# When the absolute sums of the W_proj pieces are queued in the first fc stage of a recurrent block with a ternary-weight feed-forward layer

**Profile.** The page is one execution under the profiler, slowest core; times in us unless marked ns, Lnnn a source line. Parts: engine busy times, 40 slices in busy tenths (PEclk is TensorE's granted clock), DMA queues, the critical chain, the costliest instruction groups (busy, mean ns, idle before and its releaser), DMA issues.

```text
span 1350.4 us, 18567 instructions; the slowest of 8 cores (1344.9 to 1350.4 us)
## 1 busy us (share of the span) xinstructions
PE 1246.4 (92%) x6260; PEld 526.2 (39%) x6260; DVE 841.3 (62%) x1508; ACT 755.1 (56%) x1165; POOL 23.2 (2%) x44
## 2 busy tenths in 40 slices
PE   2755677999999999999999999999999999999998
PEld 0212233444444444444444434444444434444443
DVE  3688667866557836676557836675557835675333
ACT  3688797854557363863467273864467264851310
POOL 2000001200000000000000000000000000000000
PEclk8877899989999999999999999999999999999999
DMA  9953865622000210012000210022000200000001
GB/s 209 288 189 108 245 208 172 195 63 71 1 1 25 63 39 1 8 47 71 0 1 24 69 34 1 9 58 60 1 1 24 78 25 1 9 32 24 1 24 39
DMA packets 32782, 85.13 MB, mean 63 GB/s; under 512 B 4016, under 2 KB 4016, under 8 KB 32688
## 3 DMA queue, kind: packets, MB, share of 16 engines
q1 hardware_dynamic: 26928, 67.16, 16.8%
q0 software_dynamic: 5760, 16.78, 5.0%
HBM read 71.34 MB, written 16.78 MB: 65 GB/s over the span
## 4 chain that ended last, share of the span: by engine, by line
PE 77%; ACT 10%; issue 5%; DVE 4%; DMA 3%; SPq 0%; ACTq 0%; DVEq 0%; POOL 0%; POOLq 0%
PE yp L589 30%; PE gp L466 28%; PE gp L345 13%; PE pS L493 2%; DMA wp_f<-wp 1%; ACT gp L357 1%; ACT qi L661 1%; PE pS L269 1%; ACT gp L363 1%; ACT stx L661 1%; ACT wp_f L638 1%; ACT stq L219 1%; ACT t_a L367 1%; PE pS L242 1%; DMA lam_pp<-lam 1%
## 5 line engine op out<-in xcount | busy, mean ns | idle before, releaser
L466 PE MATMUL gp<-ln,wfc_f 128*128 128x512 bf16 x2048 | 460.7, 382 | 3.0 <-DVE wfc_f L667 3.0
L589 PE MATMUL yp<-g_f,wp_f 128*128 128x512 bf16 x2048 | 454.9, 380 | 0.5 <-DVE tmp L605 0.5
L476 ACT ACTIVATE g_f<-gp 128x512 bf16<-128x512 f32 x256 | 152.3, 597 | 343.3 <-PE gp L466 337.5
L466 PEld LDWEIGHTS gp<-ln,wfc_f 128*128 128x128 fp8e4 x2048 | 194.9, 98 | 264.9 <-issue 44.2
L589 PEld LDWEIGHTS yp<-g_f,wp_f 128*128 128x128 fp8e4 x2048 | 198.2, 98 | 252.7 <-issue 18.4
L482 DVE TENSOR_TENSOR gsq_f<-g_f 128x512 bf16<-128x512 bf16 x256 | 108.7, 425 | 236.7 <-ACT g_f L476 219.5
L345 PE MATMUL gp<-ln,wr_q 128*128 128x512 bf16 x512 | 126.3, 390 | 18.7 <-ACT t_a L367 6.6
L345 PE MATMUL gp<-ln,wi_q 128*128 128x512 bf16 x512 | 122.8, 383 | 5.3 <-DVE t_q L388 4.4
L510 DVE TENSOR_SCALAR g_f<-g_f,lnw_pp 128x512 bf16<-128x512 bf16 x256 | 87.0, 348 | 18.5 <-PE pS L493 18.5
L357 ACT ACTIVATE gp<-gp 128x1024 f32<-128x1024 f32 x64 | 64.5, 1008 | 52.6 <-PE gp L345 52.4
L219 ACT ACTIVATE stq<-xb 128x512 bf16<-128x512 f32 x128 | 79.0, 618 | 7.1 <-DVE xb L411 4.9
(11 more groups left out here) (157 smaller groups left out, 1066.0 us busy)
## 6 DMA issues: line engine op xcount, KB each, us to landing
wp_f<-wp SPq DMA_DIRECT2D x32, 512.0 KB, 6.3
y<-xb SPq DMA_DIRECT2D x64, 256.0 KB, 3.0
xb<-x SPq DMA_DIRECT2D x48, 256.0 KB, 4.1
ln<-wp POOLq DMA_DIRECT2D x10, 512.0 KB, 4.9
wp_f<-wp POOLq DMA_DIRECT2D x9, 512.0 KB, 5.9
xb<-x SPq DMA_DIRECT2D x8, 512.0 KB, 7.3
wfc_f<-wfc SPq DMA_DIRECT2D x8, 512.0 KB, 19.5
g_f<-wfc SPq DMA_DIRECT2D x8, 512.0 KB, 18.7
```

The costliest lines, as they stand in the source:

```text
L466: fn = lambda E, d=d: E.matmul(bank(h % 4), wfc_q[:, h * D + d * 128:h * D + (d + 1) * 128], ch(ln[k % 2], d), start=(d == 0), stop=(d == ...
L476: gelu_tok[(k, h)] = p.op("scalar", lambda E: E.activation(ch(g_sb, h), bank(h % 4), AF.Gelu))
L589: fn = lambda E, kh=kh: E.matmul(pY[b][:, :], wp_q[:, (d * NH + kh) * 128:(d * NH + kh + 1) * 128], ch(g_sb, kh), start=(kh == 0), stop=(k ...
```

**Old kernel.**

- time, median of 3 runs: 1350.52 us (1350.01 to 1352.36)
- profiled execution, its own time: 1351.9 us
- span of the profiled core, the slowest of 8: 1350.4 us (the others from 1344.9 us)
- busy: TensorE, VectorE, ScalarE: 1246.4 us (92%), 841.3 us (62%), 755.1 us (56%)
- granted TensorE clock, mean: 0.97
- DMA over the span: 85.13 MB, 63 GB/s

**Reference program.**

```python
x = x + _L0_attn_ref(_layernorm(x, axis=-1), W_r, W_i, lambd)      # x: (16, 2048, 1024) f32
x = x + _L0_ffn_ref(_layernorm(x, axis=-1), W_fc, ln_w, ln_b, W_proj)

def _L0_attn_ref(x, W_r, W_i, lambd):
    r = sigmoid(einsum('btd,ed->bte', x, W_r)); i = sigmoid(einsum('btd,ed->bte', x, W_i))
    log_a = 8.0 * r * log_sigmoid(lambd)
    a = exp(log_a); b = sqrt(maximum(1.0 - exp(2.0 * log_a), 0.0)) * (i * x)
    ...                                       # h_t = a_t * h_(t-1) + b_t along t

def absmean(W):                               # ternary weights, one scale for the whole matrix
    gamma = mean(abs(W)) + 1e-6
    return sign(W / gamma) * minimum(round(abs(W / gamma)), 1.0)

def _L0_ffn_ref(x, W_fc, ln_w, ln_b, W_proj): # W_fc: (4096, 1024), W_proj: (1024, 4096)
    h = gelu(einsum('btd,hd->bth', x, absmean(W_fc)), approximate=False)
    h = layernorm(h, ln_w, ln_b)
    return einsum('bth,dh->btd', h, absmean(W_proj))
```

**Patch.** The step at which each load is requested is noted (`wp_step`). A sum is queued once four steps have passed since that request, and at most two are queued in a step; none in step 20, and in step 30 all that are left and have been requested in step 29 or before. Which engine takes which sum, and where it is written, is decided by the same code as before.

```diff
@@ -742,7 +742,8 @@
     tok_inv_fc = total_to_inv(0, 0)
 
 
-    wp_in, wp_abs = {}, {}
+    wp_in, wp_abs, wp_step = {}, {}, {}
+    step_0 = 0
     p_order = [int(z[1]) for z in FC_PLACE if z[0] == "P"]
     wp_seq = [(8 + n, p_order[n % 8]) for n in range(24)] + [(i, i) for i in p_order]
     p_done = {}
@@ -754,6 +755,7 @@
             i, s = wp_seq[wp_next]
             p.wait("sync", p_done.pop(s))
             wp_in[i] = p.dma(place(f"P{s}"), WP[i, :, :], f"d_P{s}")
+            wp_step[wp_next] = step_0
             wp_next += 1
 
     wp_n = 0
@@ -793,7 +795,8 @@
     fc_next = 4
 
     def feed0_gelu(h):
-        nonlocal fc_next
+        nonlocal fc_next, step_0
+        step_0 = h
         while fc_next < min(NH, 4 + -(-3 * (h + 1) // 2)):
             fc_quant(fc_next)
             fc_next += 1
@@ -802,8 +805,10 @@
         if h == 16:
             ln_first[(1, 0)] = [fc_a["L0"]]
             ln_first[(1, 1)] = [fc_a["L1"]]
-        while wp_n < NH and wp_n in wp_in_order() and h >= 5 + 0.72 * wp_n and not (h == 20 and wp_n % 4 != 3):
+        todo = 0 if h == 20 else NH if h == 30 else 2
+        while todo and wp_n in wp_step and wp_step[wp_n] + (1 if h == 30 else 4) <= h:
             wp_abs_next(h)
+            todo -= 1
         if h == 30:
             p.wait("tensor", *[wp_abs[i] for i, s in wp_seq])
             tok_inv_p.append(total_to_inv(NH, 2))
```

**Estimate beforehand.** ScalarE's waits in the first block's first fc stage were taken as the bound, transfers as second limit. 9.5 us of waits removed, less 1.0 and 2.0, gave 6.5 us gained: 1344.0 us, range 1339.0 to 1349.0.

**After the run.** Change in run time: -0.16%.

The change makes the kernel 0.16% faster: 1349.28 us against 1350.93 us, medians of 20 runs each, taken side by side; the ratio is 0.9984, 95% interval 0.9977 to 0.9990. By this ratio about 2.2 us were gained where 6.5 were forecast (the medians of 20 lie 1.65 us apart). The ratio leaves out two of the 20 executions of each kernel, slow ones of over 1550 us (in those of the changed kernel the cores of one die were granted a clock of 0.80 to 0.83).

What follows compares the result with a forecast made beforehand.

Steps and rivals of the forecast that it cites:

- At most 7.6 + 1.9 = 9.5 us goes: First fc stage, first block, steps 9 to 12: upper limit of ScalarE waits removed, for late pieces (7.6) and VectorE (1.9).
- The 2.7 us before sum 5 in step 9: ScalarE's wait for piece 5, counted within the 7.6 us; the piece would be summed in step 11 instead of 9.
- The 1.9 us behind VectorE in step 12: One ScalarE wait in steps 9 to 12, counted as removable; VectorE was said to have absolute sums of late pieces queued.
- 7.6 us: Steps 9 to 12: total of two ScalarE waits before absolute sums whose 512 KB piece has not landed.
- 9.5 - 1.0 - 2.0 = 6.5 us: Net gain in the first fc stage: waits removed, less one sum ahead of the end, less waits that come back.
- The wait before sum 8 in step 11: ScalarE's 5.0 us wait for piece 8, to go because the piece is summed in step 14 instead of 11.
- 2 us of waits that come back between steps 15 and 24: Allowance of 2 us for returning waits, since transfers are the second limit and full from 150 to 180 us.
- the transfers can move forward by some microseconds: Transfers have 4.1 us free between 140 and 150 us, so can move forward, but not by all of 9.5 us.
- One sum more ahead of the end, 1.06 us: Loss of 1.06 us: the last absolute sum moves from step 28 to 27, ahead of the gelu ending the stage.
- the last steps are bound by TensorE: End of the first fc stage: TensorE's 6.5 us of waits bind the last steps and mostly stay.
- The other side named in the prediction, two VectorE sums in step 4 holding back the squares: Strongest counter-case: these and two sums per step in 14 to 18 only move waits; 1351.5 us, chance slower 0.06.

**Why the prediction was wrong, and what the change did.**

**What the measured outcome comes from.** The kernel is 2.2 us (0.16%) faster, not 6.5, because about two thirds of what the change removed came back as other waits, the largest of which had for the most part been hidden under one that was removed. In the mean of 8 cores 6.3 us of waits of ScalarE for W_proj pieces went, and 3.2 us came back at once as a wait of the gelu of step 9 for TensorE, 1.1 us more as a wait for x in step 14. This main cause was tested by one edit made in both orders: with the fc group of step 9 queued on TensorE ahead of the matmuls that need the square of step 7, the 3.2 us were gone on all 8 cores and the stage went from 84.4 to 82.3 us. The new order then ran at 0.9974 (0.9963 to 0.9984) of the kernel before instead of 0.9984 (0.9977 to 0.9990), while the old order with the same edit ran at 1.0004, that is, the same. The two intervals of the new order overlap, so that the wait is what the edit shows beyond doubt, and its worth in time less so. The change for the most part uncovered TensorE's lateness, which the wait for a piece had hidden; about 1.0 of the 3.2 us is an estimate of what it added to it.

**"At most 7.6 + 1.9 = 9.5 us goes": this step failed, in three ways.**

- The 2.7 us before sum 5 in step 9 (2.3 in the mean of 8 cores) were counted as gain. But the matmuls of the gelu behind that sum were done only about when the piece landed: in the mean 0.2 us before it, from 2.4 us before to 0.9 us after. After the change the gelu of step 9 started 21.8 us after the first one, just as before, although the 1.04 us of the sum no longer stood ahead of it either: the sum had run while TensorE was late, and now takes its time in step 11. So in this step 2.3 us of waiting went and 3.2 came. The list of waits names the producer that came last, not the one that came second, and the prediction never asked when group 9, the fc matmuls of step 9, was done. The trace of before had the answer: TensorE idle for 2.96 us before the sums of squares, then 4.53 us for groups 9 and 10.
- The 1.9 us behind VectorE in step 12 were taken for a wait behind absolute sums of late pieces. It is a wait for the quantization that frees place G3 for the gelu of step 12: ScalarE's half of piece 22, VectorE's second half of piece 22, VectorE's first half of piece 23, then the gelu. None of these is an absolute sum. It was 1.9 us before and 1.6 us after, on all cores, so that 0.3 us went where 1.9 were counted.
- 7.6 us was the sum of the one profiled core, the slowest. The mean of the 8 cores is 6.3 us.

In the terms of the forecast's sum, 9.5 - 1.0 - 2.0 = 6.5 us, the means of 8 cores are: 6.3 + 0.3 us went, 3.2 + 0.3 us came back at once as waits for TensorE in steps 9 to 11, 1.1 us came back before x, and the late steps gained 0.4 us instead of losing 1.0. That leaves 2.4 us. The wait before sum 8 in step 11, 4.0 us in the mean, was the part that the prediction had right: it went, and no wait for that piece came back in step 14.

**"2 us of waits that come back between steps 15 and 24": about half, and at another place.** 1.1 us came back, before step 15, as a wait for the block of x, whose request stood behind six W_proj pieces. With the three last of these requested behind it, that wait was gone on all cores, no sum waited instead in steps 15 and 16, and the kernel ran at 0.9971 (0.9960 to 0.9982). That the transfers can move forward by some microseconds was not borne out by the change alone: they did so on the core that the prediction had read, but in the mean of 8 cores the last piece landed 0.9 us later, counted from the first gelu, though it was requested 1.1 us earlier. It cost little, 0.3 and 0.9 us of waiting on two cores in step 25.

**"One sum more ahead of the end, 1.06 us": not seen as a loss.** The waits of the late steps fell from 6.7 to 6.3 us although the last sum moved ahead of the gelu of step 27. ScalarE had stood 2.3 us before TensorE in step 25 of the old order, and now stands there for 0.2 us, the sums filling the time; 1.2 us more of waiting for TensorE stand before the gelus of steps 28 and 29. That the last steps are bound by TensorE was right.

**The other side named in the prediction, two VectorE sums in step 4 holding back the squares, was a real mechanism, and smaller than the hidden lateness.** TensorE's idle time before the sums of squares rose from 2.96 to 3.62 us on the core compared. With three VectorE sums cut from 1024 to 8 columns it fell to 2.56 us and the wait of the gelu of step 9 from 3.2 to 1.55 us in the mean, and the changed kernel ran at 0.9974 (0.9963 to 0.9985); the same cut in the old order gave 0.9998 (0.9988 to 1.0007).

**What stays open.** How much of the difference between 82.3 us (group 9 moved) and 84.4 us of stage is fixed and how much is the granted clock of the single execution. With group 9 moved, TensorE kept its full clock in this stretch on all 8 cores, so the two come together there. Whether both cures, group 9 and the request of x, add up was not tried. Nor is it known why the last pieces landed later on six of the 8 cores.

**What to carry to other kernels.**

Before a wait is counted as gain, find out when everything else that the same instruction and the ones behind it need was done; the gain is the distance to the second latest, and here it was 0 of 2.3 us in one step. Look at all cores before a wait or a transfer is read: on the core read first the transfers had moved forward, on six of the other seven they ended later. On an engine that takes its instructions in order, ask what stands behind the wait and what stands behind the same producer in the other engines' queues. And where requests share one queue, moving the consumer forward makes the place of each request count: look for small, early-needed loads behind large, late-needed ones.

**What the runs showed of the hardware.**

TensorE's clock made the same idle time cost different amounts. In two kernels TensorE idled for 3.62 us before the sums of squares of step 8. With the x request moved, on core 0, the granted clock stayed at 1.00 (2.4 GHz) behind it, and the gelu waited 1.67 us:

```profile
137.17 0.39 PE L493 MATMUL pS<-g_f,ones_bf 128*32 128x512 bf16 x2 [3.62 <-DVE gsq_f L482]
```

```profile
138.00:140.00 2.00, 2.00 (x10) 0.92 (x10) 1.69 (x4) 0.33 (x2) 0.00 (x0) 1.00 0.80 168
```

In the changed kernel, on core 5, it was 0.50 (1.2 GHz), and the gelu waited 3.79 us:

```profile
138.00:140.00 2.00, 2.00 (x6) 0.76 (x5) 1.25 (x4) 0.00 (x0) 0.00 (x0) 0.50 0.57 147
```

So 2.1 of the 3.8 us are the clock. With three VectorE sums cut, the idle time before the same matmuls was 1.5 to 1.7 us in the old order, and the clock stayed at 1.00 on all 8 cores; in the new order it was 2.6 to 2.7 us, and the clock stayed on three cores and fell on five. That an idle TensorE falls from 2.4 to 1.2 GHz is what the Trainium skill says in "TensorE: Matmul & The Clock Gate", section "What's actually happening". The traces agree, but idle times of 2.6 us ended either way, and so did those of 3.6 us.
